# Queries of two heads in one transpose, carried to their rows by GpSimd's transfers

**Trace summary.** The page is one execution under the profiler, slowest core; times in us unless marked ns, Lnnn a source line. Parts: engine busy times, 40 slices in busy tenths (PEclk is TensorE's granted clock), DMA queues, the critical chain, the costliest instruction groups (busy, mean ns, idle before and its releaser), DMA issues.

```text
span 822.5 us, 24521 instructions
## 1 busy us (share of the span) xinstructions
PE 782.8 (95%) x8886; PEld 694.2 (84%) x8886; DVE 670.8 (82%) x1481; ACT 660.0 (80%) x1051; POOL 303.5 (37%) x674
## 2 busy tenths in 40 slices
PE   5789999999999999999999999995899999999995
PEld 4668888888888888888888888874899999999995
DVE  6888888888888888888888888875788778787881
ACT  5679999899899998998998999994466677777772
POOL 6311034254252452442533524324304424343433
PEclk9899999999999999999999999998799999999999
DMA  9931202022020120220211202007634657576732
GB/s 290 284 75 28 40 10 59 9 53 47 15 60 28 34 61 15 47 60 3 61 36 26 60 22 40 28 6 247 209 125 133 147 157 233 151 236 171 222 78 33
DMA packets 54645, 74.76 MB, mean 91 GB/s; under 512 B 4732, under 2 KB 47356, under 8 KB 54524
## 3 DMA queue, kind: packets, MB, share of 16 engines
q1 hardware_dynamic: 45372, 56.34, 21.4%
q0 software_dynamic: 9152, 16.85, 12.2%
HBM read 65.68 MB, written 16.37 MB: 100 GB/s over the span
## 4 chain that ended last, share of the span: by engine, by line
PE 90%; DVE 3%; DMA 2%; issue 2%; POOL 2%; ACT 1%; DVEq 0%; POOLq 0%; SPq 0%; ACTq 0%
PE ps L923 28%; PE ps L942 15%; PE ps L906 14%; PE ps L1646 13%; PE ps L1661 12%; PE ps L888 2%; PE ps L998 2%; PE ps L1672 1%; PE ps L1635 1%; DMA slots_x<-y_row,slot_of 1%; PE ps L967 1%; PE ps L987 1%; DVE scores L702 0%; DMA scores<-in_L_gnn_x 0%; ACT scores L474 0%
## 5 line engine op out<-in xcount | busy, mean ns | idle before, releaser
L923 PE MATMUL ps<-ident,scores 128*128 128x128 f32 x2048 | 275.9, 278 | 4.2 <-ACT scores L474 2.1
L923 PEld LDWEIGHTS ps<-ident,scores 128*128 128x128 f32 x2048 | 227.8, 141 | 52.8 <-ACT probsT L503 16.7
L474 ACT ACTIVATE scores<-scores,row_min 128x2048 f32<-128x2048 f32 x127 | 256.1, 2017 | 1.6 <-DVE row_min L702 1.6
L503 ACT COPY probsT<-ps 128x512 f32<-128x512 f32 x384 | 212.5, 588 | 53.0 <-PE ps L923 53.0
L702 DVE CUSTOM_DVE_ANT_0 scores<-ps,mask,row_min 128x1024 f32<-128x1024 f32 x128 | 164.4, 1284 | 35.3 <-DVE row_min L692 21.2
L692 DVE CUSTOM_DVE_ANT_0 scores<-ps,mask 128x1024 f32<-128x1024 f32 x128 | 156.6, 1223 | 27.7 <-PE ps L906 23.8
L906 PE MATMUL ps<-keysT,queriesT 96*128 96x512 f32 x512 | 152.5, 419 | 3.6 <-DVE row_min L702 1.7
L942 PE MATMUL ps<-probsT,values 128*32 128x128 f32 x4096 | 138.0, 276 | 0.2
L942 PEld LDWEIGHTS ps<-probsT,values 128*32 128x32 f32 x4096 | 104.3, 109 | 21.2 <-issue 21.2
L1364 POOL DMA_INDIRECT out<-y_sb,ids x43 | 76.4, 1776 | 120.2 <-ACT y_sb L1426 108.4
L906 PEld LDWEIGHTS ps<-keysT,queriesT 96*128 96x128 f32 x512 | 87.2, 191 | 16.6 <-DVE row_min L702 3.1
(11 more groups left out here) (236 smaller groups left out, 1074.3 us busy)
## 6 DMA issues: line engine op xcount, KB each, us to landing
w_raw<-in_L_ffn_W SPq DMA_DIRECT2D x32, 1024.0 KB, 7.1
mask<-in_adj POOLq DMA_DIRECT2D x16, 512.0 KB, 6.0
slots_x<-probsT SPq DMA_DIRECT2D x16, 260.0 KB, 6.9
x_in_sb<-slots_x SPq DMA_DIRECT2D x16, 260.0 KB, 2.7
scores<-in_L_gnn_x SPq DMA_DIRECT2D x4, 512.0 KB, 7.6
x_q<-in_x SPq DMA_DIRECT2D x16, 128.0 KB, 2.5
probsT<-in_x SPq DMA_DIRECT2D x1, 2048.0 KB, 14.5
values<-in_L_gnn_v SPq DMA_DIRECT2D x1, 2048.0 KB, 18.5
```

Of the source, the lines that this page charges most:

```text
L474: nc.scalar.activation(buf, buf, ACT.Exp, bias=row_min[:, 1, g % 4:g % 4 + 1], scale=-1.0, accum_out=row_sum[:, bass.ds(t * H + g, 1)]).th ...
L503: nc.scalar.copy(probsT[:, g, BPG * grp:BPG * grp + BPG, :], t_ps[grp % 2][:, :].rearrange("p (c n) -> p c n", n=P)).then_inc(act_ev, 1)
L923: last = nc.tensor.transpose(t_ps[grp % 2][:, i * P:i * P + P], scores[:, h % SM, m:m + P], ident[:, :])
```

**Old kernel.**

- median of 3 runs: 821.97 us (821.39 to 823.3)
- profiled execution: 824.22 us, its span 822.5 us
- granted TensorE clock, mean: 0.981
- TensorE busy (matmuls): 782.8 us, 95%
- VectorE, ScalarE, GpSimd busy: 670.8, 660.0, 303.5 us
- TensorE busy, 100 to 500 us: 400.00 of 400 us
- ScalarE and VectorE busy, 100 to 500 us: 363.96 and 347.31 us
- share of the chain of waits: PE, DVE, POOL, ACT: 90%, 3%, 2%, 1%

**Computes.**

```python
def layer(x, adj, x2, v, Wg, bg, W1, b1, W2, b2):
    q, k, vv = heads(layernorm(x)) * 32 ** -0.5, heads(x2), heads(v)     # 8 heads of 32 columns
    scores = where(adj > 0, einsum("hnd,hmd->hnm", q, k), -9e15)
    x = x + merge(einsum("hnm,hmd->hnd", softmax(scores), vv))
    xf = layernorm(x)
    w, idx = top_k(xf @ Wg + bg, 2)                                      # 2 of 16 experts for each row
    combine = einsum("tk,tke->te", softmax(w), one_hot(idx, 16))
    return x + sum(combine[:, e:e + 1] * (gelu(xf @ W1[e] + b1[e]) @ W2[e] + b2[e]) for e in range(16))
```

**Change tried.** The parts of a query are laid out for two heads side by side, high and low of head i beside high and low of head i + 4, so that four transposes of 128 x 128 give all eight heads; TensorE makes them once for a tile, at head 5 of the tile before. ScalarE copies the bank whole to `q_held`, and GpSimd issues four transfers within the core that carry it to the rows of `queriesT`: two for heads 0 to 3 before it picks the experts, two for heads 4 to 7 after it. The first tile's queries are copied by ScalarE and VectorE instead. `yT` and the last tile's rows share the memory of `q_both`. The roots of tiles 1 to 15 move from VectorE to GpSimd, except for their seed; the input of tile 1 is loaded ahead of the padding; and behind the last tile VectorE makes its last copy of `o_ps` before the slot numbers of tile 14, not after them.

```diff
--- before.py
+++ after.py
@@ -58,7 +58,9 @@
     values = shared.place("values", [P, NT, D], F32, VALUES_AT)
     masks = [sb(f"mask{i}", [P, N], BF16) for i in range(2)]
     queriesT = sb("queriesT", [KS, H, P], F32R)
-    q_nat = sb("q_nat", [P, H, 3, DH], F32R)
+    q_both = sb("q_both", [P, 2 * BANK], F32R)
+    q_nat = q_both[:, 0:BANK].rearrange("p (i s c d) -> p i s c d", s=2, c=2, d=DH)
+    q_held = q_both[:, BANK:2 * BANK]
     x_q = sb("x_q", [P, D], F32)
     x_mid = sb("x_mid", [P, D], F32)
     xn = sb("xn", [P, D], F32)
@@ -86,7 +88,7 @@
     ediff = sb("ediff", [P, 1], F32)
     wt_sum = sb("wt_sum", [P, 1], F32)
     diff = sb("diff", [P, 1], F32)
-    yT = sb("yT", [P, DC * P], F32)
+    yT = q_both[:, 2 * BANK - DC * P:2 * BANK].bitcast(F32)
     y_stats = sb("y_stats", [P, 6], F32)
     y_mv = sb("y_mv", [P, 2], F32)
     y_small = sb("y_small", [P, 8], F32)
@@ -120,7 +122,8 @@
     adj_in, xq_in, xr_in = sem("adj_in"), sem("xq_in"), sem("xr_in")
     mask_done, dve_waited = sem("mask_done"), sem("dve_waited")
     xn_done, hi_done, q_split = sem("xn_done"), sem("hi_done"), sem("q_split")
-    q_tr, q_ev = sem("q_tr"), sem("q_ev")
+    q_tr, q_ev, q_dup = sem("q_tr"), sem("q_ev"), sem("q_dup")
+    q_in = [sem(f"q_in{i}") for i in range(2)]
     first_min, row_ready, exp_done = sem("first_min"), sem("row_ready"), sem("exp_done")
     dve_ev, act_ev = sem("dve_ev"), sem("act_ev")
     outT_ev, o_tr = sem("outT_ev"), sem("o_tr")
@@ -135,6 +138,7 @@
     consts_ready = sem("consts_ready")
     last_step, last_id, pads_zero = sem("last_step"), sem("last_id"), sem("pads_zero")
     root_done = sem("root_done")
+    seeded, root_step = sem("seeded"), sem("root_step")
 
 
     FAST = NT - 2
@@ -153,7 +157,7 @@
     last_fp = sb("last_fp", [P, TOPK], F32)
     last_row_id = sb("last_row_id", [P, 1], F32)
     last_mid = (y_mid, x_mid)
-    last_rows = (y_row, q_nat[:, :, :, :].rearrange("p h c d -> p (h c d)")[:, 0:TOPK * WIDTH].bitcast(F32)
+    last_rows = (y_row, q_both[:, 0:TOPK * WIDTH].bitcast(F32)
                  .rearrange("p (k w) -> p k w", w=WIDTH))
 
 
@@ -229,7 +233,7 @@
                 sp.dma_start(slots_x[row + whole:row + first_rows, :], pad_row[0:first_rows - whole, :]).then_inc(padded, 16)
 
         def tile(phase, it, odd):
-            if phase in (FIRST, MID):
+            if phase == MID:
                 wait(sp, xn_done, it + 1)
                 sp.dma_start(x_q[:, :], x_t[it + 1]).then_inc(xq_in, 16)
             if phase != FIRST:
@@ -238,6 +242,8 @@
                 wait(sp, x1_ready, it)
                 sp.dma_start(x1_t[it - 1], x1_sb[:, :]).then_inc(x1_out, 16)
 
+        sp.wait_ge(xn_done, 1)
+        sp.dma_start(x_q[:, :], x_t[1]).then_inc(xq_in, 16)
         pad_regions()
         tiles(tile)
         sp.wait_ge(x1_ready, NT - 1)
@@ -263,33 +269,50 @@
         nc.gpsimd.tensor_copy(pad_row[:, ID:ID + 1].bitcast(I32), pad_id[:, :]).then_inc(pads_ready, 1)
 
 
+        def other_roots():
+
+            at = slice(1, NT)
+            var, root, new = veps[:, at], rstd[:, at], newton[:, at]
+            pool.wait_ge(seeded, 1)
+            for turn in range(3):
+                nc.gpsimd.tensor_tensor(new, root, root, ALU.mult).then_inc(root_step, 1)
+                pool.wait_ge(root_step, 4 * turn + 1)
+                nc.gpsimd.tensor_tensor(new, new, var, ALU.mult).then_inc(root_step, 1)
+                pool.wait_ge(root_step, 4 * turn + 2)
+                nc.gpsimd.tensor_scalar(new, new, -0.5, 1.5, ALU.mult, ALU.add).then_inc(root_step, 1)
+                pool.wait_ge(root_step, 4 * turn + 3)
+                nc.gpsimd.tensor_tensor(root, root, new, ALU.mult).then_inc(root_step, 1)
+                pool.wait_ge(root_step, 4 * turn + 4)
+            nc.gpsimd.tensor_scalar(nscale[:, at], root, -SCALE, None, ALU.mult).then_inc(ln_ready, 1)
+
         def split_queries(t):
 
             wait(pool, xq_in, 16 * t + 16)
             if isinstance(t, int) and t < 2:
                 pool.wait_ge(ln_ready, t + 1)
-            wait(pool, q_split, t)
+            wait(pool, q_split, 2 * t)
             row = [P, D]
             nc.gpsimd.tensor_tensor(out=x_mid[:, :], in0=x_q[:, :], in1=mean_var[:, bass.ds(t, 1), 0].to_broadcast(row),
                                     op=ALU.subtract).then_inc(xn_done, 1)
             wait(pool, xn_done, t + 1)
-            wait(pool, q_tr, 2 * t)
+            wait(pool, q_tr, t)
             scale = nscale[:, bass.ds(t, 1)].to_broadcast(row)
             nc.gpsimd.tensor_tensor(out=xn[:, :], in0=x_mid[:, :], in1=scale, op=ALU.mult)
-            for c in range(2):
-                nc.gpsimd.tensor_tensor(out=q_nat[:, :, c, :], in0=x_mid[:, :].rearrange("p (h d) -> p h d", d=DH),
-                                        in1=nscale[:, bass.ds(t, 1)].unsqueeze(2).to_broadcast([P, H, DH]),
+            for s in range(2):
+                nc.gpsimd.tensor_tensor(out=q_nat[:, :, s, 0, :], in0=x_mid[:, s * P:s * P + P].rearrange("p (i d) -> p i d", d=DH),
+                                        in1=nscale[:, bass.ds(t, 1)].unsqueeze(2).to_broadcast([P, BATCH, DH]),
                                         op=ALU.mult).then_inc(hi_done, 1)
             wait(pool, hi_done, 2 * t + 2)
-            nc.gpsimd.tensor_tensor(out=q_nat[:, :, 2, :], in0=xn[:, :].rearrange("p (h d) -> p h d", d=DH),
-                                    in1=q_nat[:, :, 0, :].bitcast(F32), op=ALU.subtract).then_inc(q_split, 1)
+            for s in range(2):
+                nc.gpsimd.tensor_tensor(out=q_nat[:, :, s, 1, :], in0=xn[:, s * P:s * P + P].rearrange("p (i d) -> p i d", d=DH),
+                                        in1=q_nat[:, :, s, 0, :].bitcast(F32), op=ALU.subtract).then_inc(q_split, 1)
 
         for q in range(4):
             if q == 2:
                 split_queries(0)
             for t in keys_of(q):
                 pool.wait_ge(k_hi, 2 * t + 2)
-                nc.gpsimd.tensor_tensor(out=k_nat[t % 4][:, :, 1, :], in0=x2_all[:, t, :].rearrange("p (h d) -> p h d", d=DH),
+                nc.gpsimd.tensor_tensor(out=k_nat[t % 4][:, :, 2, :], in0=x2_all[:, t, :].rearrange("p (h d) -> p h d", d=DH),
                                         in1=k_nat[t % 4][:, :, 0, :].bitcast(F32), op=ALU.subtract).then_inc(k_split, 1)
 
         nc.gpsimd.memset(ones[:, :], 1.0)
@@ -374,10 +397,17 @@
             if phase in (FIRST, MID):
                 wait(pool, row_ready, H * it)
                 pool.dma_start(masks[1 - odd][:, :], adj_t[it + 1]).then_inc(adj_in, 16)
+                if phase == FIRST:
+                    other_roots()
                 split_queries(it + 1)
             if r is not None:
                 normalise(r)
+            if phase in (FIRST, MID):
+                place_queries(it + 1, 0)
+            if r is not None:
                 pick_experts(r)
+            if phase in (FIRST, MID):
+                place_queries(it + 1, 1)
             if phase != FIRST:
                 wait(pool, xr_in, 16 * it)
                 wait(pool, att_ready, it)
@@ -385,6 +415,17 @@
                 nc.gpsimd.tensor_tensor(out=x1_sb[:, :], in0=att[:, :], in1=x_res[:, :], op=ALU.add).then_inc(x1_ready, 1)
             if r is not None:
                 scatter(r)
+
+        def place_queries(t, half):
+
+            if half == 0:
+                pool.wait_ge(q_ev, 3 + t)
+            else:
+                pool.wait_ge(s_done, 2 * H * t)
+            at, heads = 2 * DH * half, slice(BATCH * half, BATCH * half + BATCH)
+            held = q_held.rearrange("p (h n) -> p h n", n=P)
+            pool.dma_start(queriesT[0:2 * DH, heads, :], held[at:at + 2 * DH, :, :]).then_inc(q_in[half], 16)
+            pool.dma_start(queriesT[2 * DH:KS, heads, :], held[at:at + DH, :, :]).then_inc(q_in[half], 16)
 
         def last_rows_of(r):
 
@@ -414,7 +455,8 @@
                                         in_=last_rows[i][:, k, :], in_offset=None).then_inc(scattered, 16)
 
         tiles(tile)
-        pool.wait_ge(q_tr, 2 * NT)
+        pool.wait_ge(q_tr, NT)
+        pool.wait_ge(q_in[1], 32 * (NT - 1))
         nc.gpsimd.memset(last_rows[1][:, :, WT + 1:WIDTH], 0.0).then_inc(pads_zero, 1)
         ts(last_row_id[:, :], row_id[:, :], float(P), None, ALU.add).then_inc(last_id, 1)
         pool.wait_ge(last_id, 1)
@@ -428,7 +470,7 @@
         def key_high(t):
 
             wait(act, k_tr, t - 3)
-            for c in (0, 2):
+            for c in (0, 1):
                 nc.scalar.copy(k_nat[t % 4][:, :, c, :], x2_all[:, t, :].rearrange("p (h d) -> p h d", d=DH)).then_inc(k_hi, 1)
 
         def copy_keys(t):
@@ -436,11 +478,18 @@
             nc.scalar.copy(keysT[:, :, t * P:t * P + P], s_ps[t % 2][0:KS, :].rearrange("p (h n) -> p h n", n=P)
                            ).then_inc(k_act, 1)
 
-        def copy_queries(t, half):
-            wait(act, q_tr, 2 * t + half + 1)
-            wait(act, s_done, 2 * (H * (t - 1) + BATCH * half + BATCH))
```

(85 more changed lines are left out.)

**Predicted.** TensorE was taken to bound the kernel where the change acts: 6.6 us from dropped transposes plus 1.5 us in the first tile less 1.6 us of waiting gave 6.5 us, so 815.5 us, range 810.8 to 823.5.

**Outcome.** Faster: a run takes 0.6% less time than it did.

The changed kernel takes 817.24 us (814.98 to 818.87, 5 runs) against 821.89 us before: 0.994 of the time, 95% interval 0.9925 to 0.9956. That is 4.65 us gained, inside the range and on the forecast side, but less than the 6.5 us of the sum. The profiled execution took 818.87 us.

The account below looks back on a forecast made before the run.

Parts of the forecast that it names:

- the 6.5 us of the sum: Whole kernel: 6.6 us from dropped transposes plus 1.5 us in the first tile, less 1.6 us of waiting.
- 6.6 us less 1.6 us of waiting: TensorE: 0.44 us saved in each of 15 tiles, less waiting for GpSimd's picks in 13 tiles.
- 0.1 to 0.15 us of waiting: TensorE waits this long in each of 13 tiles, as GpSimd's two issues delay the picks; 1.6 us in all.
- end of the picks against start of the rank: Middle tile: picks ended at 319.33, TensorE wants them at 319.91; with the issues ahead they end at 319.5 to 319.9.
- ScalarE isn't the limit: Each tile: ScalarE loses a copy of 0.6 us, but it isn't the limit, so no gain counted.
- Landing is no problem: Transfers for heads 0 to 3 have almost 7 us between ScalarE's copy and the next tile's first score.
- First tile: 1.5 us: VectorE leads there; moving root steps from the chain at 46.64 to 48.30, and a shorter stretch before, gains 1.5 us.
- The last copy, left out: Moved last copy: given no size in the sum.
- The forecast of a slower kernel: Issues cost twice 0.60 us, TensorE waits 0.8 us in 13 tiles, 10.4 against 8.1 us gained: 824.3 us; slower 0.15.
- the mask's 0.60 us: GpSimd: one issue of a mask took 0.60 us, used as the cost of each transfer's issue before the picks.

**Why the prediction came out on the right side with the wrong sum.**

**The main cause of the measured 4.65 us is the side moves, above all the shorter first tile, and not the dropped transposes.** With the roots on GpSimd, the early load and the moved last copy alone, and the queries transposed twice in a tile as before, the kernel took 820.35 us, 0.9965 of the time (0.9948 to 0.9981), where the whole change gave 0.994 (0.9925 to 0.9956). From TensorE's first score to tile 2 passed 74.53 us, not 76.62. In the 13 middle tiles, where the transposes were dropped, a tile fell only from 32.62 to 32.55 us.

**Middle tiles: 6.6 us less 1.6 us of waiting, forecast; 0.85 us, measured.** The forecast took 0.44 us, the price of a group of transposes, from each of 15 tiles, since TensorE's chain there had no gap. It allowed 0.1 to 0.15 us of waiting in a tile where GpSimd issues two transfers before it picks the experts of each row, which TensorE then ranks; ScalarE and VectorE it put at nothing. This is the step that failed. Per tile 0.07 us were left of 0.44 us, so 0.37 us were lost, 4.8 us in 13 tiles, 4.1 us of it at the rank. The price itself was about right: two groups dropped ahead of tile 2, where nothing is ranked, brought 0.74 us of 0.88 us. Three things were missed:

- The wait was named and its place was right, but its size was read as "end of the picks against start of the rank": 319.33 against 319.91 us in a tile of the kernel before, 0.58 us of slack. TensorE's own row has the rank at 319.74, and from the end of the picks to the rank pass 0.25 to 0.28 us even where TensorE plainly waits (two more issues ahead of the picks, 13 tiles), so the slack was about 0.15 us. The picks ended 0.44 us later than before, which the forecast had within its bounds; less the slack, 0.29 us were to be lost, and the mean of 13 tiles is 0.31 us. With the two more issues the time went to 830.86 us, and TensorE's wait for the picks was listed with 14.8 us in 13 tiles.
- Putting the picks first did not bring the 0.44 us back (818.71 us): in four tiles the later transfer then kept the next tile's first score waiting, 3.2 us in all.
- "ScalarE isn't the limit" held only while TensorE waited at the rank. With no wait of TensorE listed (SyncE issues the transfers) a tile took 32.40 us; with one copy of ScalarE and one of VectorE halved as well, which leaves part of the probabilities out, 32.20 us, which is 32.62 less nearly the whole 0.44. So taking the wait at the rank away gave 0.15 us per tile, and the other 0.20 us, about half of what TensorE gave up, was held by these copies; the waits at the rank hid that.

**Landing is no problem, forecast: right for this order.** Issued right after ScalarE's copy, the transfers took 2.3 us (median), with almost 7 us to go. It fails in four of 13 tiles when they are issued 2.6 to 3.0 us later, behind the picks. The Trainium skill, DMA: Bandwidth & Descriptors, section "Anatomy of one DMA — SWDGE (gpsimd) path", fits a transfer issued by GpSimd with 2.0 us plus its bytes at 436 KB per us, an estimate of 2.3 us for 128 KB; the trace agrees with its median of 2.3 us, but the same transfers reached 3.7 us at most.

**First tile: 1.5 us, forecast; 2.1 us, measured** (76.62 to 74.53 us from the first score to tile 2 with the moves alone). The stretch was the right one, its size a little low; how much of it the early load brought, and not the roots, wasn't tried.

**The last copy, left out.** Between tile 15 and the last rows 1.7 us were gained. In the kernel before, VectorE's last copy stood behind slot numbers that waited for a transfer of 6.40 us to the experts' slots. With the copy put back behind the slot numbers that transfer took 5.55 us, the work behind the copy came 0.26 us later in the trace, and the time of 819.3 us doesn't differ beyond the intervals. What the rest of the 1.7 us is stays open.

**The forecast of a slower kernel, with 0.8 us of waiting in each tile, did not come:** an issue took 0.50 to 0.64 us, about as the mask's 0.60 us.

**That the time lies inside the range is in part luck.** The queries' own change, forecast at 5.0 us, brought about 1.2 us in the profiled executions (0.85 us in the middle, 0.35 us before it). The 0.6 us more of the first tile, the 1.7 us at the end and 0.7 us behind it, the last two in no term of the sum, made up for most of that.

**What to carry to other kernels.**

Where an engine shows no gap in its chain, ask how late each of its partners already is: work taken from it is worth only what the tightest partner leaves, and the partner can hide behind another wait until that wait is taken away. Read slack between engines from the end of one instruction to the start of the next one that it releases, less the time that passes between them where the second really waits (0.25 to 0.30 us here), not end against start. An issue of a transfer is work of the engine that issues it, 0.5 to 0.6 us each on GpSimd; put it behind anything that the busiest engine waits for, or on an engine with nothing else to do, and then look whether the transfer still lands in time.

**What the runs showed of the hardware.**

- One GpSimd issue cost 0.54 to 0.64 us whether the transfer held four heads or two: splitting two transfers into four took 1.0 us more in each tile for the same bytes.
- Transfers of 128 KB within the core landed in 2.3 us issued by GpSimd and in 2.2 us issued by SyncE (medians); what SyncE saves is GpSimd's time, not the landing.
- A TensorE that has to wait a little pays more than the wait: behind the 0.28 us gap the first rank stood with 0.17 us in the chain, where in the full pipeline it stood with 0.01 us.
